# Energies by strip pairs, weighted sums on four column groups, state-space block by feature chunks, dense products in TensorE's gaps

### What does this kernel compute?

```python
x = x + _L0_xattn_ref(_layernorm(x), ctx_1024, ...)
x = x + _L0_attn_ref(_layernorm(x), ...)              # gated recurrence
x = x + _L0_ffn_ref(_layernorm(x), ...)               # experts
x = x + _L1_xattn_ref(ctx_1024, ctx_1024, _layernorm(x), mask, ...)
x = x + _L1_attn_ref(_layernorm(x), ...)              # state-space block
x = x + _L1_ffn_ref(_layernorm(x), ...)               # experts

# _L1_xattn_ref: 16 heads of 8 features, 64 queries and 128 keys in each batch row
energy = jnp.einsum('nqhd,nkhd->nhqk', q, k)
energy = jnp.where(mask == 0, jnp.float32(-1e+20), energy)
attn = jax.nn.softmax(energy / jnp.sqrt(jnp.float32(EMBED_SIZE)), axis=3)
out = jnp.einsum('nhql,nlhd->nqhd', attn, v).reshape(n, q_len, EMBED_SIZE)
return jnp.einsum('nqd,df->nqf', out, fc_weight)

# _L1_attn_ref: 256 inner features
xp, gate = jnp.split(jnp.einsum('bsd,ed->bse', layernorm(x), W_in) + b_in, 2, axis=-1)
xc = silu(causal depthwise convolution of xp, 4 taps)
u = (einsum(xc, W_c) + b_c) * sigmoid(einsum(xc, W_d) + b_d)
h = h * A_diag + u_t * Bm;  y = sum(h * A)            # scan over the positions
out = einsum(y * sigmoid(gate), W_out) + b_out + x

# _L1_ffn_ref: 8 experts, the best 2 weighted, 128 -> 512 -> 128
h = gelu(layernorm_e(x) @ w1[e] + b1[e]) @ w2[e] + b2[e]
out = out + combine[..., e] * h
```

### What does the change do?

- Energies: a task now covers two of a tile's four strips of 32 rows (eight heads), so there are eight such tasks of two banks each. The mask product, which covers all 128 rows before, uses rows 0 to 63 for one bank and 64 to 127 for the other.
- Weighted sums: before, the probabilities (128 columns) are loaded as weights and 18 columns of values are streamed. After, the values of one head with a column of ones (9 columns) are loaded into one of four groups of 32 columns, and 64 columns of probabilities are streamed. The result comes out transposed, so ScalarE copies it to SBUF once per tile and four transposes turn it back before the division on VectorE, which is now two instructions on 128 rows.
- The copy of the transposed probabilities is plain (before it also sorts by batch row); VectorE makes three of four, ScalarE the fourth.
- State-space block: projection, taps, convolution, tanh, swish, the drives, the second tanh and the scan are tasks of one 128-feature chunk each, where one task took both chunks. The bias product stands in a task of its own.
- `plan` separates what a task needs from what only frees its bank, and returns the gap on the engine ahead of each task. Ahead of selected TensorE tasks, between the wait for the bank and the wait for the data, stand bf16 products of 512 columns whose results are never read: 0.8 of the planned gap, 0.22 us each.
- PSUM banks are given out anew, so that these products have a bank to write to.

```diff
...
+DUMMY = 0.22
...
+        gaps[name] = starts[name] - max([free.get(engine, 0.0)] + [seen[other] for other in frees])
...
+copied_on = lambda k: "ACT" if k % 4 == 3 else "DVE"
...
+        add("top", k, "DVE", 0.7, ("energy", s), before("top", 1))
         add("prob", k, "ACT", 1.15, ("top", k), before("prob", 1), before("probT", 4))
-        add("probT", k, "PE", 0.45, ("prob", k), before("probT_copy", 1))
-        add("probT_copy", k, "ACT" if k % 2 else "DVE", 0.6, ("probT", k), before("attend", 2))
-        add("attend", k, "PE", 0.82, ("probT_copy", k), before("attend", 1), ("rows", t - 1) if k % GROUPS == 0 and t else None)
+        add("probT", k, "PE", 0.45, ("prob", k), frees=(before("probT_copy", 1),))
+        add("probT_copy", k, copied_on(k), 0.65, ("probT", k), before("attend", 2))
+        used = None if k % GROUPS or t == 0 else ("rows", 2) if t == 3 else ("o_copy", t - 1)
+        add("attend", k, "PE", 0.5, ("probT_copy", k), before("attend", 1), frees=(used,))
         if k % GROUPS == GROUPS - 1:
-            add("rows", t, "DVE", 1.0, ("attend", k))
+            add("o_copy", t, "ACT", 0.6, ("attend", k), ("o_back", t - 2) if t >= 2 else None)
+            add("o_back", t, "PE", 0.45, ("o_copy", t), frees=(("q_copy", t) if t < 2 else None,))
+            add("rows", t, "DVE", 0.7, ("o_back", t))
...
+        for c in range(C_CH):
+            prior = lambda what: (what, u, c - 1) if c else None
+            add("project", u, "PE", 0.43, ("e_xT", u), prior("project"), e=c, frees=(other("scan", 1) if c == 0 else other("e_add") if u else ("rows", 1),))
+            add("taps", u, "ACT", 0.9, ("project", u, c), prior("taps"), e=c)
+            add("convolve", u, "DVE", 1.55, ("taps", u, c), prior("convolve"), e=c)
+            add("x_tanh", u, "ACT", 0.41, ("convolve", u, c), prior("x_tanh"), e=c)
+            add("swish", u, "DVE", 0.45, ("x_tanh", u, c), prior("swish"), e=c)
+        add("gates", u, "PE", 0.87, ("e_xT", u), frees=(("taps", u, 0),))
...
+        FILL = 0.8
...
+            def fill(task, bank):
+
+                for _ in range(int(FILL * GAPS[task] / DUMMY)):
+                    dense(bank)
+
+            def dense(bank):
+
+                nc.tensor.matmul(bank[:], chip.ident_b[:].rearrange("p g q -> p (g q)"), chip.mask_add[:].rearrange("p j k -> p (j k)"),
+                                 start=True, stop=True, skip_group_check=True)
+
+            def copied(k):
+
+                if copied_on(k) == "ACT":
+                    pe.wait_ge(probT_sa, sum(copied_on(i) == "ACT" for i in range(k + 1)))
+                else:
+                    pe.wait_ge(probT_sd, sum(copied_on(i) == "DVE" for i in range(k + 1)))
+
+            dense(bank_o)
...
                 elif what == "energy":
-                    t, groups = k, range(GROUPS)
+                    t, groups = k // 2, (2 * (k % 2), 2 * (k % 2) + 1)
+                    if k >= 2:
+                        pe.wait_ge(prob_ready, 2 * (k - 1))
+                    fill(task, bank_e[groups[0]])
                     pe.wait_ge(q_sb[t // TPH], 1)
-                    if k:
-                        pe.wait_ge(prob_ready, GROUPS * k)
                     for r in groups:
-                        nc.tensor.matmul(bank_e[r][:], chip.ident_b[:], chip.mask_add[:].rearrange("p j k -> p (j k)"),
+                        half = slice(S * (r % 2), S * (r % 2) + S)
+                        nc.tensor.matmul(bank_e[r][:], chip.ident_b[half, :, :].rearrange("p g q -> p (g q)"),
+                                         chip.mask_add[half, :, :].rearrange("p j k -> p (j k)"),
                                          start=True, stop=False, skip_group_check=True)
                     for g in range(2):
                         for r in groups:
@@ -1314,85 +1359,107 @@
                                                     skip_group_check=True)
                     last.then_inc(energy, 1)
                 elif what == "probT":
+                    if k:
+                        copied(k - 1)
+                    fill(task, bank_t)
                     pe.wait_ge(prob_ready, k + 1)
-
-                    if k % 2:
-                        pe.wait_ge(probT_sb, k // 2 + 1)
-                    elif k:
-                        pe.wait_ge(probT_sa, k // 2)
                     for i in range(UP):
                         last = nc.tensor.transpose(bank_t[:, i * P:(i + 1) * P], prob[:, k % 4, i, :], chip.ident[:])
                     last.then_inc(probT_ps, 1)
                 elif what == "attend":
                     t, r = k // GROUPS, k % GROUPS
-                    if k % 2:
-                        pe.wait_ge(probT_sa, k // 2 + 1)
-                    else:
-                        pe.wait_ge(probT_sb, k // 2 + 1)
-                    if r == 0 and t:
-                        pe.wait_ge(z_ready, t)
+                    if r == 0 and t == 3:
+                        pe.wait_ge(z_ready, 3)
+                    elif r == 0 and t:
+                        pe.wait_ge(o_sb, t)
+                    copied(k)
                     for g in range(2):
-                        for p in range(UP // 2):
-                            cols = (g * PAIRS + r * UP // 2 + p) * 2 * VW
-                            h0 = UP * r + 2 * p
-                            last = nc.tensor.matmul(bank_o[:, cols:cols + 2 * VW], probT[:, k % 2, g, 2 * p:2 * p + 2, :].rearrange("p j q -> p (j q)"),
-                                                    chip.v[:, 2 * t + g, h0:h0 + 2, :].rearrange("p h f -> p (h f)"), start=True, stop=True)
+                        for j in range(UP):
+                            at = r * P + g * S
+                            last = nc.tensor.matmul(bank_o[32 * j:32 * j + HD + 1, at:at + S], chip.v[:, 2 * t + g, UP * r + j, :],
+                                                    probT[:, k % 2, j, S * g:S * g + S], start=True, stop=True)
                     last.then_inc(o_ps, 1)
+                elif what == "o_back":
+                    if k < TPH:
+                        pe.wait_ge(q_sb[k], 1)
+                    pe.wait_ge(o_sb, k + 1)
+                    for r in range(GROUPS):
+                        last = nc.tensor.transpose(bank_ob[k][:, r * P:(r + 1) * P], oT[:, k % 2, r, :], chip.ident[:])
+                    last.then_inc(ob_ps, 1)
...
+                elif what == "project":
+                    if u and c:
+                        pe.wait_ge(e_added[0], 1)
+                    elif u:
+                        pe.wait_ge(sd_scaled[0], C)
+                    elif c:
+                        pe.wait_ge(z_ready, TPH)
+                    if u == 0 and c == 0:
+                        fill(task, bank_b)
                     pe.wait_ge(ex_sb[u], 1)
-                    if u:
-                        pe.wait_ge(sd_ready[0] if what == "project" else e_added[0], 1)
-                    elif what == "project":
-                        pe.wait_ge(q_sb[1], 1)
-                    bank, first, done = (bank_xd, 0, xp_ps[u]) if what == "project" else (bank_gc, C, gate_ps[u])
+                    nc.tensor.matmul(bank_p[c][:, 0:HALF], chip.weight("w_inT")[:, c * P:(c + 1) * P],
+                                     xT_e[:, u, :], start=True, stop=True).then_inc(xp_ps[u], 1)
...
                 elif what in ("drive_d", "drive_c"):
-                    pe.wait_ge(xs_ready[u], 1)
-                    pe.wait_ge(xp_sb[u] if what == "drive_d" else gate_sb[u], 1)
-                    bank, w, done = (bank_xd, "w_dT", d_ps[u]) if what == "drive_d" else (bank_gc, "w_cT", c_ps[u])
+                    bank, w, done = (bank_b, "w_dT", d_ps[u]) if what == "drive_d" else (bank_a, "w_cT", c_ps[u])
+                    if what == "drive_d":
+                        pe.wait_ge(xp_sb[u], C)
+                    else:
+                        pe.wait_ge(gate_sb[u], 1)
+                    fill(task, bank) if c == 0 else None
+                    pe.wait_ge(xs_ready[u], c + 1)
                     for f in range(C):
-                        for i in range(C):
-                            last = nc.tensor.matmul(pair(bank)[:, f, :], chip.weight(w)[:, i * CH + f * P:i * CH + (f + 1) * P],
-                                                    xc[:, u, i, :], start=(i == 0), stop=(i == C - 1))
-                    last.then_inc(done, 1)
+                        last = nc.tensor.matmul(pair(bank)[:, f, :], chip.weight(w)[:, c * CH + f * P:c * CH + (f + 1) * P],
+                                                xc[:, u, c, :], start=(c == 0 and f == 0), stop=(c == C - 1 and f == C - 1),
+                                                skip_group_check=True)
+                    if c == C - 1:
+                        last.then_inc(done, 1)
...
+                elif what == "e_bias":
+                    pe.wait_ge(sd_ready[u], C)
+                    nc.tensor.matmul(bank_b[:, 0:HALF], chip.ones[:], chip.b_out[:].rearrange("p t d -> p (t d)"),
```

(99 more changed lines are left out.)

173 lines of the change are left out of this document (86 added, 87 removed).

### Where does the old version spend its time?

The page is one execution under the profiler, slowest core; times in us unless marked ns, Lnnn a source line. Parts: engine busy times, 40 slices in busy tenths (PEclk is TensorE's granted clock), DMA queues, the critical chain, the costliest instruction groups (busy, mean ns, idle before and its releaser), DMA issues.

```text
span 265.7 us, 3566 instructions; the slowest of 8 cores (257.8 to 265.7 us)
## 1 busy us (share of the span) xinstructions
PE 202.2 (76%) x1212; PEld 161.4 (61%) x1212; DVE 134.5 (51%) x406; ACT 117.7 (44%) x311; POOL 41.4 (16%) x94
## 2 busy tenths in 40 slices
PE   6482557684533899974698998969867999999994
PEld 6240324251223798962175856668746999998994
DVE  1436568787246239534415244671874574464331
ACT  1241475858303132323435244481139555637550
POOL 2403040202030895003000002000030002000000
PEclk9977555557555589996757575776959999999999
DMA  6999999000000000000000000000000000000000
GB/s 129 255 341 328 342 344 316 38 0 0 0 1 0 0 4 0 2 0 0 0 0 4 0 0 2 0 0 0 1 2 0 0 2 0 4 21 0 2 0 22
DMA packets 2920, 14.36 MB, mean 54 GB/s; under 512 B 324, under 2 KB 1622, under 8 KB 2134
## 3 DMA queue, kind: packets, MB, share of 16 engines
q1 hardware_dynamic: 2342, 13.26, 15.5%
q10 hardware_dynamic: 560, 0.87, 1.6%
HBM read 13.86 MB, written 0.26 MB: 53 GB/s over the span
## 4 chain that ended last, share of the span: by engine, by line
PE 41%; DVE 7%; ACT 3%; issue 2%; POOL 1%; ACTq 0%; DVEq 0%; POOLq 0%
PE d_bk L1436 11%; PE d_bk L1338 5%; PE d_bk L1324 3%; PE d_bk L1373 3%; PE d_bk L1312 3%; PE d_bk L1418 3%; PE d_bk L1307 3%; PE d_bk L1419 2%; PE d_bk L1420 2%; DVE d_xc L1614 2%; PE d_bk L1364 1%; DVE d_probT L1591 1%; PE d_bk L1290 1%; DVE c_z L1603 1%; PE d_bk L1300 1%
## 5 line engine op out<-in xcount | busy, mean ns | idle before, releaser
L1523 ACT ACTIVATE d_h<-d_bk,c_w 128x256 f32<-128x256 f32 x64 | 25.1, 479 | 21.1 <-PE d_bk L1420 21.1
L1436 PE MATMUL d_bk<-c_w,d_h 128*128 128x128 f32 x256 | 30.6, 275 | 0.0
L1436 PEld LDWEIGHTS d_bk<-c_w,d_h 128*128 128x128 f32 x256 | 29.6, 192 | 0.3 <-ACT d_h L1523 0.2
L1338 PEld LDWEIGHTS d_bk<-c_v,d_probT 128*128 128x128 f32 x128 | 21.3, 250 | 0.8 <-issue 0.7
L1338 PE MATMUL d_bk<-c_v,d_probT 128*128 128x18 f32 x128 | 20.3, 300 | 0.3 <-DVE c_z L1603 0.3
L1418 PE MATMUL d_bk<-d_fT_hi,c_w_hi 128*128 128x256 f32 x64 | 19.5, 305 | 0.7 <-ACT d_h L1523 0.7
L1324 PE MATMUL d_bk<-c_ident,d_prob 128*128 128x128 f32 x64 | 14.3, 364 | 6.6 <-DVE d_probT L1591 4.0
L1585 DVE TENSOR_REDUCE d_negtop<-d_bk 128x4 f32<-128x512 f32 x16 | 10.2, 683 | 16.6 <-PE d_bk L1312 16.6
L1324 PEld LDWEIGHTS d_bk<-c_ident,d_prob 128*128 128x128 f32 x64 | 10.1, 193 | 13.2 <-ACT d_prob L1460 6.8
L1419 PE MATMUL d_bk<-d_fT_lo,c_w_hi 128*128 128x256 f32 x64 | 17.9, 279 | 0.0
L1420 PE MATMUL d_bk<-d_fT_hi,c_w_lo 128*128 128x256 f32 x64 | 17.8, 279 | 0.0
(11 more groups left out here) (272 smaller groups left out, 433.2 us busy)
## 6 DMA issues: line engine op xcount, KB each, us to landing
c_w<-ffn_w SPq DMA_DIRECT2D x2, 2048.0 KB, 20.2
c_gate<-ffn_gate SPq DMA_DIRECT2D x1, 2048.0 KB, 28.9
c_up<-ffn_up SPq DMA_DIRECT2D x1, 2048.0 KB, 34.5
c_down<-ffn_down SPq DMA_DIRECT2D x1, 2048.0 KB, 39.2
c_w<-pack SPq DMA_DIRECT2D x1, 1224.0 KB, 11.9
c_w<-pack ACTq DMA_DIRECT2D x1, 594.0 KB, 10.8
c_ctx_t<-ctxT SPq DMA_DIRECT2D x2, 256.0 KB, 7.9
c_ctx_n<-ctx SPq DMA_DIRECT2D x1, 512.0 KB, 11.6
```

The costliest lines, as they stand in the source:

```text
L1338: last = nc.tensor.matmul(bank_o[:, cols:cols + 2 * VW], probT[:, k % 2, g, 2 * p:2 * p + 2, :].rearrange("p j q -> p (j q)"), chip.v[:, 2 ...
L1436: last = nc.tensor.matmul(answer_bank(i, t), h[:, i % 2, m, t * P:(t + 1) * P], chip.w2[:, e * M + m, :], start=(m == 0), stop=(m == M - 1))
L1523: nc.scalar.activation(h[:, i % 2, m, :], pair(bank_h[m // 2])[:, m % 2, :], ACT.Gelu, bias=chip.weight("b1")[:, e * M + m:e * M + m + 1]) ...
```

### What were the times without the change?

| | |
|---|---|
| time, median of 3 runs | 267.49 us (267.01 to 268.08) |
| profiled execution | 267.53 us |
| span of its slowest core (core 4) | 265.7 us |
| spans of the eight cores | 257.8 to 265.7 us |
| mean granted TensorE clock of the cores | 0.761 to 0.796 |
| busy on the slowest core: TensorE | 202.2 us (76%) |
| VectorE | 134.5 us (51%) |
| ScalarE | 117.7 us (44%) |
| GpSimd | 41.4 us (16%) |

### What was predicted before the run?

It took the last stage's first part as a chain of waits at low clock, the second as TensorE-bound. Savings 12 + 4 + 3 - 1.5 - 1.5 = 16 us early, 3 later, 19 in all: 248 us, 8 in 10 between 235 and 260.

### Did it help?

Run time went down by 8.1%.

The changed kernel takes 245.93 us (median; 245.62 to 246.83) against 267.69 us for the kernel before in the same session: a ratio of 0.919 (0.915 to 0.924). The profiled execution took 245.84 us, with spans of 241.9 to 244.1 us on the eight cores and mean granted clocks of 0.825 to 0.845. Now and then the cores of one die run an execution of any kernel at a lower clock and some per cent longer; the ratios leave such executions out, the times are medians of all.

A forecast was written before the change was run, and what follows sets the result against it.

The forecast's parts named there:

- clock 12 us: Last stage's first part, 130 to 204 us: TensorE's clock rises from 0.70 towards 1.00, saving 12 us.
- weighted sums 4 us: Weighted sums on the first part's chain: nine-column loads halve the task time, saving 4 us over eight or nine tasks.
- Energies in two passes, 1.5 us lost: Energies in the last stage's first part: splitting costs about 0.5 us more for each of three tiles.
- State-space block by chunks, 3 us: State-space block, both halves: convolutions overlap other engines' work; 3 us saved, fewer small VectorE operations in row scaling included.
- 3 us more in the later part: Later second-half work finds the clock already up, saving some 3 us beyond the early part.
- the 16 us forecast: Early saving in the last stage, summed as 12 + 4 + 3 - 1.5 - 1.5 us.
- The way to a slower kernel: Clock doesn't rise, dense products delay real ones by 6 us, narrow sums don't overlap: 272 us; slower given 0.08.

### Why was the prediction right, and which of its terms were not?

**The main cause.** TensorE's clock. In the kernel before it is at 0.65 of full speed from 130 to 160 us and at 0.70 from 130 to 204 us; in the kernel after it is at 1.00 from 120 to 165 us. Neither part of the change does that alone. With 15 dense products left out, the clock is at 0.53 from 120 to 150 us and the kernel takes 257.8 us, 12 more than the 245.9 of the full change (and 267.7 of the kernel before). With the old weighted sums back and the dense products kept, the clock falls to 0.50 on five of eight cores before 150 us and the kernel takes 265.1 us. With dense products alone added to the kernel before, it takes 263.9 us, 3 less. The dense products bring the clock up in a gap that stands idle anyway; the new sums keep it there. The prediction said that the clock would rise from 0.70 towards 1.00 and that this was the largest term. That was right.

**Why the new sums keep the clock.** It is not that they leave TensorE busier. With the old form put back, one core was busy for 8.00 of 8 us at full clock, and its clock was halved by the end of the next 4; with the new form the same core was busy for 7.61 of those 8 us, and its clock stayed at 1.00. Two dense products in each of 16 units, 7 us of work added to the same old sums, hold the clock at 1.00 on all eight cores and cut the time from 265.1 to 252.0 us. So what TensorE does in its busy time decides. The old form spends 0.80 us of a unit (four heads of one tile), at full clock, on loads of 128 columns of weights for products of 18 columns each, the new one 0.34 us on loads of 9 columns for products of 64; that this is what the clock responds to is argued, not shown. The Trainium skill, in "TensorE: Matmul & The Clock Gate", Part 1, says that the clock's level follows how busy TensorE has been and that activity is what releases it. The dense products at the head agree with it (0.66 without them, 1.00 with them, from 120 to 130 us on one core of the kernel before); but a busy share of 100% in the profile, shortly ahead of a clock of 0.50, shows that the busy time of the profile can't be taken for that activity.

**The two terms, clock 12 us and weighted sums 4 us, were sized apart, and they don't add.** The kernel loses 12 us when the dense products are taken out and 19 us when the old sums are put back, out of 22 in all. The order in which they are taken decides the share of each, since the new sums act on the clock too. That their sum of 16 was close owes something to luck: the chain of waits up to the first product of an expert's second layer, which holds both, lost 14 us of TensorE (56.4 to 42.6). The prediction also summed only the chain from 129.8 us on. The stage starts at 119.9 us, and the same tasks up to that point took 9.9 us before and 8.2 us after: 1.7 us that no term had counted.

**Weighted sums at half the time.** The task went from 1.52 us at low clock, and 0.92 at a higher one, to 0.34 us at full clock, less than half. At equal full clock the old form takes 0.80 us, so 0.46 us a task and some 4 us over the eight or nine tasks on the chain: the size of the term was right. On the three cores on which the old sums kept the full clock to 150 us the kernel ended only about 3 us later than with the new ones. The 16 instructions of a new task take 220 ns each, 3.5 us one after the other, so about ten are under way at a time. The Trainium skill, in "TensorEngine Tiling (Array Packing)", Key Properties, says that different tiles can load and multiply in parallel; the four groups of 32 columns are such tiles, and the overlap in the trace agrees. In the old form, without such groups, 8 products of at least 181 ns share 0.80 us, about two at a time; how much of the difference is due to the groups and how much to the shorter loads, no run separates. Against the gain stand four transposes per tile, 0.59 to 0.66 us, and a copy.

**Energies in two passes, 1.5 us lost.** The sign was probably right; that the size came out near is luck. The prediction took 0.5 us more for each of three tiles. Side by side, eight instead of four, the same instructions occupy 4.5 us of TensorE instead of 8.7, so the split costs 1.0 us for each of four tiles at full clock. With the energies of a tile in one task again the changed kernel takes 244.1 us, 1.8 less (1.0 less by the ratios to the kernel before in the same session, 0.916 and 0.919), with overlapping intervals. But that kernel is also in another order and has 33 dense products instead of 16, and it has the first product of an expert's second layer 4.1 us earlier after the stage's start and 1.7 us more behind it. What the split alone costs in time stays open, and so does whether the clock would hold without it and without those additional products.

**State-space block by chunks, 3 us.** Too much. In whole tasks the kernel takes 248.0 us, 2 us more (1 us by the ratios, 0.923 and 0.919), with overlapping intervals. The first product of an expert's second layer comes 4.5 us earlier with chunks, and 3.0 us are lost behind it. The likely reason, which the term left out, is that TensorE is full behind that point (busy to 98%): work of the second half that isn't done in the earlier pause has to be done later.

**3 us more in the later part, because the second half finds the clock already up.** This step failed. From the first product of an expert's second layer to the end both kernels take 59.3 us on the slowest core and on the mean. The clock was already at 1.00 there before the change, as the prediction itself had read, so a clock that is up sooner had nothing to give. The first part gave more than the 16 us forecast: 18.5 us on the mean of the cores. By the chain on the slowest core, VectorE's share of it fell by 6.8 us, 17.3 to 10.5, where the prediction had put its operations within the 3 us of chunks. So the total, 19 us forecast and 21.8 measured, came near partly because errors in both directions cancelled.

**The way to a slower kernel**, a clock that doesn't rise and dense products in the way of real ones, at 272 us, did not come about. The dense products stand in a pause of some 4 us, and the planned gaps were so few that only 16 of them exist. But half of that condition is real: with the old sums the clock did fall in spite of 15 dense products at the head, and nearly all of the gain was gone (265.1 us).

**What is left open.** In the changed kernel TensorE has only the chain of the first half's state-space block and router to do from 165 to 180 us, at a clock of 0.55, and no run lifts that stretch alone. Where more dense products stood there it was higher: 0.77 on the slowest core of the kernel with undivided energies, and 1.00 on five of eight cores with the old sums and two dense products in every unit. Both kernels differ elsewhere too, so what the stretch is worth is not known. It was not tried either which part of the new weighted sums holds the clock, the narrow loads or the 64 streamed columns.

### What carries over to other kernels?

Read the granted clock beside the busy share, stretch by stretch: a TensorE that is 95% busy at 0.5 is a place to gain, and the busy share alone hides it. Here the clock fell in a phase with products of 18 columns behind loads of 128. In such a place try to swap the operands so that the long side streams (245.9 us here), or, if that can't be done, put a few dense products between them (252.0 us), and look at all cores, since the slowest one sets the time. Dense products in a pause ahead of a phase paid 12 us here where the phase held the clock afterwards, and 3 us where it didn't. And where an order is planned by program, count what an experiment moves besides its subject: putting the energies back brought 17 more dense products with it.

### What did the runs show of the hardware?

- TensorE's clock can be halved while the profile shows it busy: with the old sums core 4 was busy for 8.00 of 8 us from 130 to 138 us at 1.00 and for 3.83 of the next 4 us, and from 142 us on it was at 0.50.
- The same instructions on eight cores of one execution, with the old sums, ended between 244.7 and 263.0 us: the three cores whose clock held to 150 us first, the one whose clock fell before 130 us last. With 31 more dense products they ended between 246.0 and 249.7 us.
- Once low, the clock can stay low under load: without the dense products TensorE was busy for 26.5 of 30 us at 0.53 before it rose at about 150 us; another core was busy for all of 130 to 140 us and stayed at 0.50 for those 10 us.
- The energies' instructions, on 32 rows and 64 columns of the array, take 612 ns each whether four or eight run side by side.
